# The table of taps of a gated convolution stored in 8 transfers of 16 rows instead of 16 transfers of 8 rows

## The chip, the cores and the metric

The kernel runs on the 8 cores of one Trainium2 chip, one program for all. Each core has its own engines: TensorE (PE), VectorE (DVE), ScalarE (ACT), GpSimd (POOL) and SyncE (SP), which issues most of the DMA transfers, and 16 DMA engines that carry them. The metric is the device time of the slowest core in microseconds. Each core works on one half of one of four images and the cores exchange nothing.

## The reference

The input `x` is 4 images of 128 x 128 pixels with 128 channels. A channel norm is followed by two 7 x 7 circular depthwise convolutions (written with FFTs), which gate a scan of 8 steps; a 128 x 128 projection and a residual follow, then a norm, a router that picks 2 of 8 experts for each pixel, the experts' 128 x 128 products, and a second residual.

```python
gate_B = sigmoid(ifft_real(gB_f[None] * x_f))
b_spatial = ifft_real(B_f[None] * x_f)
a_t = a_spatial * gate_A          # a_spatial is A's taps: non-zero in one 7 x 7 corner
b_t = b_spatial * gate_B
...
log_h = heinsen_scan_log(log_coeffs, log_values)
h_final = jnp.exp(log_h[-1])
return h_final @ W_out + b_out
...
x = x + conv(_ln_c(x)); t = x as tokens
t = t + ffn(_ln_t(t))             # softmax router, top 2 of 8 experts
```

## The kernel before, in words

**Stages.** (1) Norm: a core's 160 blocks of 8 x 8 pixels with their halo are normalised in `LN_STEPS` = 20 steps of 8 blocks, on 112 partitions. `ln_load(k)` (L378 to L382) brings step k's 448 KB into one of `XB` = 6 buffers, as soon as step k - 6 has been read by ACT (`ln_xa`) and DVE (`ln_xc`). DVE takes the statistics of step k + 3 (`ln_stat`, L892) while it scales step k (`ln_apply`, L924) and writes the low halves of step k - 2 (`ln_low`, L932); ACT scales the rest of step k's blocks (L645) and writes the high halves (L653). (2) Convolution: for each of 128 channels, in 16 chunks of 8, PE multiplies the normalised pixels `XN` with a Toeplitz matrix of the channel's taps `toep` (L1157). It begins when all 20 steps of the norm are done (`ln_hi`, `ln_lo`, L1138 and L1139) and the chunk's `toep` has landed. (3) The scan in closed form, projection, router and experts, 16 steps of 4 tiles.

**The table.** DVE makes the taps of all channels in the SBUF tile `table`, one channel to a partition, each with 2 x 21 cells of 68 fp16 numbers (136 bytes). SP writes it to the DRAM tensor `tap_table`, laid out as [chunk n of 16][s of 2][j of 21][channel c in the chunk, 8][68], and `toep_load` (L391 to L401) reads it back, shifted, as Toeplitz matrices.

**SP's order**, which sets when all of this is issued (L403 to L419): loads 0 to 10, then at each k from `TABLE_STEP` = 11 on one `ln_load(k)` followed by four `table_store`s (k = 11 to 14) or, once `table_out` says that all stores have landed, by one `toep_load` of two transfers (k = 15 to 19); then the remaining `toep_load`s. SP works in order: what stands behind a blocked issue or a wait isn't issued. A `table_store(n)` takes the 8 partitions of chunk n, whose cells lie side by side in one chunk of `tap_table`. Work between the engines is ordered by semaphores; nothing is scheduled at run time.

Of the kernel before, what the change touches and what calls it, by code (L numbers as in the profile page):

```python
# [36 lines left out]
def metaformer_half_image(nc, xb, xt, xcorner, A_kernel, B_kernel, gate_A_kernel, gate_B_kernel, W_out, b_out,  # L37
# [24 lines left out]
    CH = 8  # L62
    CHUNKS = C // CH
    TB = 4
    WG = 2
# [9 lines left out]
    with ctx:  # L75
# [6 lines left out]
        def sem(name):  # L82
            return ctx.enter_context(nc.semaphore(name))
# [39 lines left out]
        table = wk[:, 0:NS * JT * ROW // 2].bitcast(f16).rearrange("p (s j n i) -> p s j n i", s=NS, j=JT, n=CELL)  # L123
# [102 lines left out]
        tbl = nc.dram_tensor("tap_table", [CHUNKS, NS, JT, CH, ROW], f16).ap()  # L226
# [29 lines left out]
        table_out = sem("table_out")  # L256
# [68 lines left out]
        def wait_from_one(eng, s, value):  # L325

            if value > 0:
                eng.wait_ge(s, value)

        NW_IN = 6  # L330
        TABLE_OUTS = CHUNKS
        CORNER_STEPS = [q for q in range(Q) if q * R // BH > BW - 1 - KS]
        PREP_ALL = 19
        CORNER_TURN = 12
# [1 line left out]
        TABLE_STEP, SETUP_STEPS = 11, 8  # L336
# [39 lines left out]
        @block.sync  # L376
        def _(sp):
            def ln_load(k):  # L378

                wait_from_one(sp, ln_xa, k - XB + 1)  # L380
                wait_from_one(sp, ln_xc, k - XB + 1)
                sp.dma_start(xload[:, k % XB], xb[:, k * LNB:(k + 1) * LNB]).then_inc(x_in[k % XB], 16)  # L382

            for k in range(XB):
                ln_load(k)

            def table_store(n):
                src = table[n * CH:(n + 1) * CH].rearrange("p s j n i -> p (s j) (n i)")
                sp.dma_start(tbl[n].rearrange("s j c x -> c (s j) x"), src).then_inc(table_out, 16)  # L389

            def toep_load(n, g):  # L391

                wait_from_one(sp, conv_done, n - TB + 1)

                w0, w1 = J0 - (g + 1) * GW + 1, J0 - g * GW + KS
                for s in range(NS):
                    src = bass.AP(tensor=tbl.tensor, offset=((n * NS + s) * JT + w0 + g * GW) * CH * ROW,
                                  ap=[[CH * ROW, w1 - w0], [1, SH], [1, RUN]])
                    row = s * HALO_W * SH
                    dst = toep[row + w0 * SH:row + w1 * SH, n % TB, g * GW:(g + 1) * GW]  # L400
                    sp.dma_start(dst.rearrange("p w c x -> p (w c x)")[:, 0:RUN], src).then_inc(toep_in[n % TB], 16)  # L401

            stored, loaded = 0, 0  # L403
            for k in range(XB, LN_STEPS):
                ln_load(k)
                if k >= TABLE_STEP and stored < TABLE_OUTS:
                    if stored == 0:
                        sp.wait_ge(table_ready, 2 * NS)
                    for n in range(stored, min(stored + 4, TABLE_OUTS)):
                        table_store(n)  # L410
                    stored += 4
                elif k >= TABLE_STEP and loaded < TB * WG:
                    if loaded == 0:
                        sp.wait_ge(table_out, 16 * TABLE_OUTS)
                        sp.wait_ge(toep_zero, TB)
                    toep_load(*divmod(loaded, WG))
                    loaded += 1
            for n in range(loaded, CHUNKS * WG):
                toep_load(*divmod(n, WG))  # L419


            sp.wait_ge(conv_done, CHUNKS)
            for k in range(XLOADS):
                sp.dma_start(xin[:, k * LSTEPS:(k + 1) * LSTEPS],
                             xt[:, k * LSTEPS * R:(k + 1) * LSTEPS * R].rearrange("p (s r) c -> p s r c", r=R))\
                  .then_inc(x2_in[k], 16)
            for n in range(Q):
                sp.wait_ge(out_ready, n + 1)
                sp.dma_start(out[:, n * R:(n + 1) * R], outs[:, n % OD]).then_inc(out_sent[n % OD], 16)
            for k in range(OD):  # L430
                sp.wait_ge(out_sent[k], 16 * len(range(k, Q, OD)))
# [815 lines left out]
def build_program():  # L1247
    nc = bass.Bass("TRN2", target_bir_lowering=False)
    f32 = mybir.dt.float32

    def given(name, shape):
        return nc.dram_tensor(name, shape, f32, kind="ExternalInput").ap()

    taps = [C, KS, KS]
    args = [given("xb", [KP, RB * WB, C]), given("xt", [NBLK, NPX, C]),
            given("xcorner", [CORNER_H * CORNER_W, C]), given("A_kernel", taps), given("B_kernel", taps),
            given("gate_A_kernel", taps), given("gate_B_kernel", taps), given("W_out", [C, C]),
            given("b_out", [C]), given("router_w", [C, E]), given("router_b", [E]),
            given("expert_w", [E, C, C]), given("expert_b", [E, C])]
    args.append(nc.dram_tensor("y", [NBLK, NPX, C], f32, kind="ExternalOutput").ap())  # L1260
    metaformer_half_image(nc, *args)
    return nc
# [49 lines left out]
```

## Time and profile before

| | us |
|---|---|
| median of 3 runs | 374.19 (372.78 to 376.63) |
| the profiled execution | 375.74 |
| span of its slowest core (7), first to last instruction | 373.7 |
| spans of cores 0 to 6 | 363.7, 368.5, 367.9, 366.6, 368.9, 367.7, 372.9 |
| busy on core 7: PE, DVE, ACT, POOL | 201.8, 299.8, 274.8, 192.9 |

The profile is one execution. Busy time is the time in which an engine executes; the chain is the sequence of work and waits that ended last, followed back from the last instruction. SPq is SyncE's own queue: the time that it spends issuing a transfer. A releaser in square brackets or behind `<-` is what ended an engine's idle time. The DMA share is the mean over the 16 DMA engines of the time in which their packets were under way.

### The profile page before, as it was taken

To read this page: it belongs to the slowest core of one execution; us is meant where nothing else is said; L and a number is where in the kernel's file an instruction comes from. 1 tells how busy PE (TensorE), PEld (TensorE's weight loads), DVE (VectorE), ACT (ScalarE), POOL (GpSimd) and SP (SyncE) were. 2 spreads that over 40 slices of the span, in tenths; PEclk is the share of its full clock that TensorE was granted. 3 is DMA by queue.
4 is the path that set the end of the run, shared out by engine and by line. 5 is a ranking of instruction groups with operands and counts; after the bars stand their busy time and mean duration, and the time that the engine had idled before them with its cause. 6 is when DMAs were issued, how large, how long until landed. Compare 5 with 4: busy or idle time off the path is not lost.

```text
span 373.7 us, 9096 instructions; the slowest of 8 cores (363.7 to 373.7 us)
## 1 busy us (share of the span) xinstructions
PE 201.8 (54%) x2085; PEld 141.5 (38%) x2085; DVE 299.8 (80%) x1160; ACT 274.8 (74%) x726; POOL 192.9 (52%) x331
## 2 busy tenths in 40 slices
PE   0000000000000799999248798888888888777781
PEld 0000000000000799999146665445555544333220
DVE  2598997456999258888944879999999999999872
ACT  1299999664898058878824979889899888876661
POOL 8300000000299998920260136777777777667784
PEclk9999999999999999999755989999999999999997
DMA  7933275747720056663580000000000000000001
GB/s 185 201 107 99 58 96 84 77 60 192 193 113 0 7 186 198 204 210 107 171 278 0 3 1 3 31 30 31 29 29 31 32 30 30 30 31 29 30 35 50
DMA packets 17651, 30.91 MB, mean 83 GB/s; under 512 B 8169, under 2 KB 9727, under 8 KB 17599
## 3 DMA queue, kind: packets, MB, share of 16 engines
q1 hardware_dynamic: 14720, 29.43, 29.6%
q10 hardware_dynamic: 2879, 0.92, 1.3%
q8 instruction: 17, 0.28, 0.3%
q14 instruction: 35, 0.29, 0.3%
HBM read 25.41 MB, written 4.93 MB: 81 GB/s over the span
## 4 chain that ended last, share of the span: by engine, by line
PE 30%; DVE 27%; issue 20%; SPq 8%; ACT 4%; ACTq 4%; DMA 2%; DVEq 1%; POOL 1%; POOLq 0%
PE PS L1157 15%; DVE work L1098 9%; SPq L389 7%; PE PS L1183 5%; DVE stats L892 4%; PE PS L1231 3%; DMA hs<-xb 2%; PE PS L1233 2%; PE PS L1232 2%; DVE mi L1064 2%; DVE XN L932 2%; ACTq L618 1%; PE PS L1165 1%; ACT work L750 1%; ACTq L626 1%
## 5 line engine op out<-in xcount | busy, mean ns | idle before, releaser
L750 ACT ACTIVATE work<-PS,wsel 128x128 f32<-128x128 f32 x256 | 83.9, 370 | 16.5 <-PE PS L1233 15.2
L1098 DVE SCALAR_TENSOR_TENSOR work<-PS,wsel,work 128x128 f32<-128x128 f32 x256 | 83.2, 339 | 8.4 <-PE PS L1233 3.7
L1157 PE MATMUL PS<-toep,XN 112*128 112x48 f16 (+1 forms) x1152 | 55.6, 214 | 43.1 <-DVE XN L932 43.1
L1157 PEld LDWEIGHTS PS<-toep,XN 112*128 112x128 f16 x1152 | 55.4, 102 | 43.4 <-issue 43.4
L1231 PE MATMUL PS<-weh,XN 128*128 128x512 f16 x128 | 48.3, 378 | 23.2 <-DVE work L1098 21.6
L892 DVE BATCH_NORM_STATS2 stats<-hs 112x6 f32<-112x128 f32 x160 | 32.8, 277 | 21.3 <-DMA hs<-xb 21.0
L1233 PE MATMUL PS<-weh,XN 128*128 128x512 f16 x128 | 48.4, 378 | 0.0
L1232 PE MATMUL PS<-wel,XN 128*128 128x512 f16 x128 | 48.4, 378 | 0.0
L457 POOL MEMSET cga<- 128x49 f32 x1 | 0.2, 191 | 87.6 <-ACT cxT L678 87.6
L553 POOL TENSOR_TENSOR work<-work 128x512 f32<-128x512 f32 x32 | 40.6, 1268 | 3.4 <-ACT work L750 3.3
L645 ACT ACTIVATE hs<-hs,nmr,rstd 112x128 f32<-112x128 f32 x84 | 33.7, 481 | 7.4 <-DVE XN L932 7.1
L1231 PEld LDWEIGHTS PS<-weh,XN 128*128 128x128 f16 x128 | 12.4, 96 | 44.1 <-issue 36.4
L768 ACT ACTIVATE work<-XN,nmr,rstd 128x128 f32<-128x128 f32 x64 | 27.8, 496 | 1.2 <-DVE nmr L1035 1.1
L653 ACT ACTIVATE XN<-hs 112x1024 f16<-112x1024 f32 x14 | 27.1, 1934 | 1.2 <-DVE hs L924 1.1
L1133 PE MATMUL PS<-identf,work 91*128 91x91 f32 x2 | 0.5, 372 | 49.9 <-DVE work L882 49.9
L1183 PE MATMUL PS<-wf,work 128*128 128x128 f32 x128 | 27.4, 340 | 0.0
L932 DVE TENSOR_TENSOR XN<-hs,XN 112x1024 f16<-112x1024 f32 x14 | 26.9, 1924 | 0.4 <-ACT XN L653 0.4
L685 ACT ACTIVATE work<-PS,sc 128x512 f32<-128x512 f32 x16 | 11.0, 689 | 20.0 <-PE PS L1157 20.0
L560 POOL TENSOR_TENSOR work<-work 128x256 f32<-128x256 f32 x32 | 23.2, 724 | 4.4 <-POOL work L553 4.1
L1183 PEld LDWEIGHTS PS<-wf,work 128*128 128x128 f32 x128 | 22.8, 222 | 2.5
L473 POOL TENSOR_TENSOR cga<-cga,prod 128x49 f32<-128x49 f32 x49 | 21.1, 430 | 0.2
L565 POOL TENSOR_TENSOR work<-work 128x512 f32<-128x512 f32 x16 | 20.3, 1266 | 0.4 <-POOL work L560 0.4
(143 smaller groups left out, 569.2 us busy)
## 6 DMA issues: line engine op xcount, KB each, us to landing
toep<-tap_table SPq DMA_DIRECT2D x64, 169.8 KB
hs<-xb SPq DMA_DIRECT2D x20, 448.0 KB, 7.7
XN<-xt SPq DMA_DIRECT2D x8, 512.0 KB, 9.2
y<-work SPq DMA_DIRECT2D x16, 256.0 KB, 2.1
tap_table<-work SPq DMA_DIRECT2D x16, 44.6 KB
raw<-expert_w ACTq DMA_DIRECT2D x1, 512.0 KB
work<-xcorner ACTq DMA_DIRECT2D x1, 91.0 KB
raw<-W_out ACTq DMA_DIRECT2D x1, 64.0 KB
```

The costliest lines, as they stand in the source:

```text
L553: g.tensor_tensor(two[:, :, 0:2 * C], two[:, :, 0:2 * C], two[:, :, 2 * C:4 * C], ALU.add).then_inc(sum_a, 1)
L645: ins = a.activation(xns[k % NBUF][:, b], xload[:, k % XB, b], ACT.Identity, scale=rstd[0:KP, k % 4, b:b + 1], bias=nmr[0:KP, k % 4, b:b + 1])
L750: ins = a.activation(ys[:, r, e * C:(e + 1) * C], PY[2 * (r % 2) + 1][:, e * C:(e + 1) * C], ACT.Copy, scale=wsel[:, n % TD, r, HALF + e:H ...
L768: ins = a.activation(xc[:, n % 2, r], x1[:, n, r], ACT.Identity, scale=rstd[:, n % 4, r:r + 1], bias=nmr[:, n % 2, r:r + 1])
L892: ins = v.bn_stats(stats[0:KP, k % 2, b], xload[:, k % XB, b])
L932: v.tensor_tensor(view[:, :, 1], xns[k % NBUF].rearrange("p b c -> p c b"), view[:, :, 0], ALU.subtract).then_inc(ln_lo, 1)
L1098: v.scalar_tensor_tensor(out=acc[:, n % OD, r], in0=PY[2 * (r % 2)][:, e * C:(e + 1) * C], scalar=wsel[:, n % TD, r, e:e + 1], in1=acc[:, ...
L1157: ins = p.matmul(into[:, :, :, lo:hi], XN[:, c, xl, s * WB:s * WB + NBLK], taps[:, :, :, u:u + hi - lo, wl], start=t == 0, stop=t == len(t ...
L1183: ins = p.matmul(PW[:, r], hT[:, r], wf[:, :], start=False, stop=True)
L1231: p.matmul(bank, hi, wh[s], start=True, stop=False)
L1232: p.matmul(bank, hi, wl[s], start=False, stop=False)
L1233: ins = p.matmul(bank, lo, wh[s], start=False, stop=True)
```

## The change

`table_store(c)` takes channel c of every chunk: partitions c, c + 8, ..., c + 120, which are 16 rows, and writes them to place c of each chunk. Eight of them write the whole table. Four are issued at k = 11 and four at k = 12; k = 13 has its `ln_load` alone; the wait for `table_out` and the first `toep_load` stand at k = 14, behind `ln_load(14)`. The pieces are the same 5376 (128 channels x 42 cells) of 136 bytes to the same addresses.

```diff
-            def table_store(n):
-                src = table[n * CH:(n + 1) * CH].rearrange("p s j n i -> p (s j) (n i)")
-                sp.dma_start(tbl[n].rearrange("s j c x -> c (s j) x"), src).then_inc(table_out, 16)
+            def table_store(c):
+
+                src = table[c::CH].rearrange("p s j n i -> p (s j) (n i)")
+                sp.dma_start(tbl[:, :, :, c].rearrange("n s j x -> n (s j) x"), src).then_inc(table_out, 16)
...
-            stored, loaded = 0, 0
+            loaded = 0
             for k in range(XB, LN_STEPS):
                 ln_load(k)
-                if k >= TABLE_STEP and stored < TABLE_OUTS:
-                    if stored == 0:
+                if TABLE_STEP <= k < TABLE_STEP + 2:
+                    if k == TABLE_STEP:
                         sp.wait_ge(table_ready, 2 * NS)
-                    for n in range(stored, min(stored + 4, TABLE_OUTS)):
-                        table_store(n)
-                    stored += 4
-                elif k >= TABLE_STEP and loaded < TB * WG:
+                    for c in range((k - TABLE_STEP) * CH // 2, (k - TABLE_STEP + 1) * CH // 2):
+                        table_store(c)
+                elif k > TABLE_STEP + 2 and loaded < TB * WG:
                     if loaded == 0:
-                        sp.wait_ge(table_out, 16 * TABLE_OUTS)
+                        sp.wait_ge(table_out, 16 * CH)
                         sp.wait_ge(toep_zero, TB)
                     toep_load(*divmod(loaded, WG))
                     loaded += 1
```

SP's program before, from the last of loads 0 to 11 on (`hs<-xb` is `ln_load`, `tap_table<-work` a `table_store`, `toep<-tap_table` the transfers of a `toep_load`; behind the names stands the shape as the transfer carries it at its destination):

```order
L382 DMA hs<-xb 112x1024 x12
L389 DMA tap_table<-work 8x42x68 x4
L382 DMA hs<-xb 112x1024
L389 DMA tap_table<-work 8x42x68 x4
L382 DMA hs<-xb 112x1024
L389 DMA tap_table<-work 8x42x68 x4
L382 DMA hs<-xb 112x1024
L389 DMA tap_table<-work 8x42x68 x4
L382 DMA hs<-xb 112x1024
L401 DMA toep<-tap_table 40x1x2173 x2
L382 DMA hs<-xb 112x1024
```

Four stores stand between each two of loads 11 to 15, and the Toeplitz loads begin behind load 15.

The same place of SP's program after the change:

```order
L381 DMA hs<-xb 112x1024 x12
L389 DMA tap_table<-work 672x1x68 x4
L381 DMA hs<-xb 112x1024
L389 DMA tap_table<-work 672x1x68 x4
L381 DMA hs<-xb 112x1024 x2
L401 DMA toep<-tap_table 40x1x2173 x2
L381 DMA hs<-xb 112x1024
```

The stores stand between loads 11, 12 and 13 alone, each has twice the pieces, loads 13 and 14 are neighbours, and the Toeplitz loads begin behind load 14. No other engine's instructions change.

## Rows read from the trace of the kernel before

**Rows 1.** Spans and granted clock of the cores.
```profile
core 6: 372.9 us, clock 0.958
core 7: 373.7 us, clock 0.958
```

**Rows 2.** The page, part 4: the chain that ended last, by line.
```profile
PE PS L1157 15%; DVE work L1098 9%; SPq L389 7%; PE PS L1183 5%; DVE stats L892 4%; PE PS L1231 3%; DMA hs<-xb 2%; PE PS L1233 2%; PE PS L1232 2%; DVE mi L1064 2%; DVE XN L932 2%; ACTq L618 1%; PE PS L1165 1%; ACT work L750 1%; ACTq L626 1%
```

**Rows 3.** Core 7's chain in order of time, 44 to 90 us: start, us, what.
```profile
53.39 5.61 SPq L389
...
70.55 4.25 SPq L389
...
74.95 8.94 DMA hs<-xb
```

**Rows 4.** DVE, core 7: start, us, instruction, [idle before <-releaser].
```profile
59.21 1.65 DVE L892 BATCH_NORM_STATS2 stats<-hs 112x6 f32<-112x128 f32 x8
...
67.83 1.64 DVE L892 BATCH_NORM_STATS2 stats<-hs 112x6 f32<-112x128 f32 x8 [4.26 <-DMA hs<-xb]
...
75.18 1.64 DVE L892 BATCH_NORM_STATS2 stats<-hs 112x6 f32<-112x128 f32 x8 [3.01 <-DMA hs<-xb]
...
83.98 1.64 DVE L892 BATCH_NORM_STATS2 stats<-hs 112x6 f32<-112x128 f32 x8 [3.91 <-DMA hs<-xb]
...
91.70 1.64 DVE L892 BATCH_NORM_STATS2 stats<-hs 112x6 f32<-112x128 f32 x8 [3.38 <-DMA hs<-xb]
...
105.34 1.63 DVE L892 BATCH_NORM_STATS2 stats<-hs 112x6 f32<-112x128 f32 x8
```

**Rows 5.** PE, core 7, from 90 us: the convolution's start and what released it.
```profile
123.86 55.56 PE L1157 MATMUL PS<-toep,XN 112*128 112x128 f16 x1152 [43.11 <-DVE XN L932]
```

**Rows 6.** SPq, core 7, in order of time.
```profile
45.56 3.82 SPq L389 DMA_DIRECT2D tap_table<-work  x4
49.52 0.41 SPq L382 DMA_DIRECT2D hs<-xb  x1
49.98 9.03 SPq L389 DMA_DIRECT2D tap_table<-work  x4
59.15 0.39 SPq L382 DMA_DIRECT2D hs<-xb  x1
...
85.62 0.45 SPq L382 DMA_DIRECT2D hs<-xb  x1
```

**Rows 7.** The table's transfers: count, issue ns min/median/max.
```profile
L389 SPq DMA_DIRECT2D tap_table<-work x16: 445/1094/5614, 45.6 to 70.5; - x16
```

**Rows 8.** The load issued at 49.5 us, core 7: time to landing.
```profile
DMA to landing us min/median/max: 9.6/9.6/9.6
```

**Rows 9.** What SP's queue waited for, core 7, 40 to 110 us.
```profile
SPq L414 <- DMA tap_table<-work: 8.4, 1, 8.4
```

**Rows 10.** The page, part 6: DMA issues, KB each, us to landing.
```profile
toep<-tap_table SPq DMA_DIRECT2D x64, 169.8 KB
hs<-xb SPq DMA_DIRECT2D x20, 448.0 KB, 7.7
```

**Rows 11.** Stretches, core 7: busy times by engine, clock, DMA share, GB/s.
```profile
54.00:58.00 4.00, 0.00 (x0) 0.00 (x0) 3.90 (x15) 4.00 (x10) 0.00 (x0) 1.00 0.42 48
...
90.00:94.00 4.00, 0.00 (x0) 0.00 (x0) 2.30 (x10) 2.10 (x3) 0.00 (x0) 1.00 0.96 249
```

**Rows 12.** DVE, core 6: the same line as in rows 4.
```profile
62.30 1.65 DVE L892 BATCH_NORM_STATS2 stats<-hs 112x6 f32<-112x128 f32 x8 [3.18 <-DMA hs<-xb]
70.69 1.65 DVE L892 BATCH_NORM_STATS2 stats<-hs 112x6 f32<-112x128 f32 x8 [4.04 <-DMA hs<-xb]
79.29 1.64 DVE L892 BATCH_NORM_STATS2 stats<-hs 112x6 f32<-112x128 f32 x8 [4.25 <-DMA hs<-xb]
85.67 1.64 DVE L892 BATCH_NORM_STATS2 stats<-hs 112x6 f32<-112x128 f32 x8 [1.50 <-DMA hs<-xb]
91.48 1.65 DVE L892 BATCH_NORM_STATS2 stats<-hs 112x6 f32<-112x128 f32 x8 [1.46 <-DMA hs<-xb]
```

More of the change, by code:

```diff
@@ L330, in metaformer_half_image @@
         NW_IN = 6
-        TABLE_OUTS = CHUNKS
         CORNER_STEPS = [q for q in range(Q) if q * R // BH > BW - 1 - KS]
```

## The prediction

> **What bounds the kernel now.** I read the spans of the cores first: the time is that of core 7 with 373.7 us, and core 6 is just behind with 372.9 [rows 1]. So whatever is changed has to help both. The chain of waits by line comes next [rows 2]: beside the compute lines, SP's queue stands in it with 7% at L389, the table store, and the loads `hs<-xb` with 2%. That is unusual, since issuing a transfer is not work that anything should wait for. The chain in order of time [rows 3] shows where: between 53 and 84 us the longest pieces are single stores that took 5.61, 4.23 (one more of this kind stands between them) and 4.25 us to issue, and then a load of 8.94 us. DVE in the same stretch [rows 4] shows whom it hurts: the statistics of steps 13, 14, 15 and 16 begin 4.26, 3.01, 3.91 and 3.38 us late, each released by a load. These are 14.56 us in all, and DVE has no other idle time of that size there. The convolution starts at 123.86, released by the last of DVE's norm work L932 [rows 5], and not by the taps, which came later than the loads in SP's order but earlier than the norm's end. So a microsecond less waiting for loads 13 to 16 is a microsecond off the start of everything behind it.
>
> Why the loads are late can be read from SP's queue [rows 6]. The first four stores issue in 3.82 us, the next four in 9.03 us, and load 13 can only go behind them, at 59.15, while its buffer had been free for some time. The stores' issue times run from 445 ns to 5614 ns with a median of 1094 [rows 7]. A program that writes the same shape each time and takes 445 ns once and 5614 another time isn't bound by the writing of the order; the queue is full and takes what the DMA engines drain. Once issued, load 12 takes 9.6 us to land [rows 8], load 13 lands by 67.83 (8.7 us), load 14 by 75.18, load 15 by 83.98. SP then waited 8.4 us for the last store [rows 9], so the table was down when load 15 was.
>
> **The price of four stores.** Loads 13 to 15 land at 67.83, 75.18 and 83.98, so a cycle of one load and four stores drains in (83.98 - 67.83) / 2 = 8.08 us. The load has 448 KB [rows 10], at 249 GB/s (what this core moved at a share of 0.96, [rows 11]) 1.84 us. Four stores are worth 6.2 us of draining.
>
> **How the change divides that.** What matters is whether those 6.2 us are a time for each DMA engine, or one for all. In the stretch 54 to 58 us SP stood in a blocked store, the queue was full and yet the DMA share was 0.42 [rows 11]: a full queue with most engines idle says that the work lay on a part of them. A store of before has 8 rows outermost, one of after 16 rows at the source and 672 pieces at the destination. I read this as 8 engines of 42 pieces each before and 16 engines of 42 each after. A store of after then costs an engine what a store of before cost it, and there are 8 instead of 16.
>
> The Trainium skill (DMA: Bandwidth & Descriptors, "Why a DMA increments its semaphore by 16 and not by 1") says that a transfer runs on the largest number of engines up to 16 that divides the slowest dimension of both its patterns. By that rule it is 8 before and 16 after (672 is 16 x 42); the share of 0.42 agrees.
>
> **Step by step on core 7.** (a) Loads 11 and 12 stand where they stood, behind none and behind four stores. Load 12 lands at 49.52 + 9.6 = 59.1, as before, just in time for 59.21: nothing. (b) Load 13 stands behind the second four. On each of the lower engines the queue ahead of it is the same as before, so it lands at 67.8 again and the wait of 4.26 stays. Where issuing twice the pieces is slower, the cover is that draining is slower still: at the best rate seen, 445 ns for 336 pieces, four stores of 672 cost 3.6 us, at the median 1094 ns twice that (8.8 us), against a cycle of 8 us. (c) Load 14 is issued right behind load 13 and not behind four more stores. It lands one load's time later, 67.8 + 1.8 = 69.6, and is wanted one step after 67.83. The step's length follows from [rows 4]: from 67.83 to 105.34 are 37.51 us for 6 steps, less waits of 3.01 + 3.91 + 3.38 = 10.30, so 4.53 a step. Wanted at 72.4: the 3.01 goes. (d) Load 15 stands behind the wait for the table and one `toep_load`. The table has landed with load 13, about 68; the load goes at about 69.7 and, with the 6.1 us that load 16 took behind Toeplitz transfers (85.62 to 91.70, [rows 6] and [rows 4]), lands at 75.8, wanted at 76.9: the 3.91 goes, with 1 us to spare. (e) Loads 16 to 19 alternate with one `toep_load` each, 448 + 2 x 169.8 = 788 KB [rows 10] or 807 thousand bytes in 4.53 us, 178 GB/s, under the 249 seen. The 3.38 goes. (f) What moves forward, the Toeplitz loads, the corner's turn on PE and ACT and GpSimd's taps behind it, hangs on the norm's steps and moves with them. No other engine becomes the bound: the last three steps in [rows 4] had no wait and took (105.34 - 91.70) / 3 = 4.55 us, so whichever engine paces an undisturbed step is in the 4.53. The convolution is paced by its own matmuls. Nothing behind 123.86 depends on absolute time, so the gain is carried to the end.
>
> Core 7 gains 10.3 us and would have 363.4. **Core 6 decides.** It waits for load 12 too (3.18), then 4.04, 4.25, 1.50 and 1.46 [rows 12]. The first two stay by (a) and (b), the last three go: 7.2 us. 372.9 - 7.2 = 365.7 us is the longest span, 8.0 under 373.7. The profiled execution took 375.74 with 2.0 around its span, and lies 1.55 over the median of 374.19, so the forecast is 367.7 for such an execution and 366.2 against the median: **366 us**.
>
> **The unknown.** No row shows a store on 16 engines. Call r the time that a piece costs an engine after, over that before. Load 13 then moves by 2 x 6.2 x (r - 1), on both cores, and the time of core 6 is 366.2 + 12.4 (r - 1) until all its waits are gone (14.43 us, r = 0.42, a floor of 359.0). The lower bound comes from the waits, the upper from r = 2, a drain that is one for all engines: +12.4. I take r = 1, since the row of a blocked stretch has idle engines in it.
>
> **Rivals.**
> - *The pieces drain faster as well* (r about 0.5). Before, 8 engines wrote neighbouring 136-byte pieces at one time, and read 8 neighbouring partitions. After, each engine is in a chunk of its own. If part of the 6.2 us was engines in each other's way, load 13 comes up to 6 us earlier. For it: one store took 445 ns and the first four 3.82 us, so the engines take such pieces faster while nothing has piled up. Against: nothing shows a conflict. Time: 366.2 - 6.2 = 360, floor 359.
> - *The drain is partly shared* (r about 1.4): 366.2 + 5 = 371. The convoy on all eight cores at once speaks for it.
> - *The drain is shared: slower.* If memory takes pieces of 136 bytes at one rate however many engines bring them, four stores of after cost 12.4 us. On core 6 load 12 comes 6.2 us later and load 13 12.4 us later, at 83.1, where the last three waits are worth 7.2: 5.2 us more, 379 us. It decides from r = 1 + 7.2 / 12.4 = 1.58 on. For it: the cores differ by 10 us in their spans with one program. Against: the idle engines in [rows 11].
> - *The wait for the table holds load 15.* It stands ahead of it now. At r = 1 it costs nothing (1 us to spare); each microsecond that the table lands later than 69 us is one of wait at step 15, up to the 3.91 of before: 370.
>
> The same page ("Specifications") says that pieces under 512 bytes make the DMA engine read and write back. The change leaves each piece at 136 bytes; if that is done engine by engine r stays 1, if memory is what it waits for this is the third rival with its 379 us. No row tells the two apart.
>
> **How the numbers follow.** Likeliest, r between 0.7 and 1.3 (362 to 370): 0.50. Faster drain (359 to 362): 0.18. Partly shared, or the table's wait (370 to 373): 0.17. Fully shared or worse (over 373.5): 0.12; the change doesn't reach the path: 0.03. The range goes from the floor to r = 1.5, 358.5 to 372.5, and leaves out about 2 in 10, most of it above. A measurement of this kernel tells 1% (3.7 us) from no change, so faster means under 370.4: 0.50 + 0.18 + 0.10; slower means over 377.9: 0.10; the rest, 0.12, lies within.
>
> **What would show it.** In the profile after: stores that issue in groups of four with only the last one long, about 8 us a group; load 13 landing at 67 to 68 us and load 14 within 2 to 3 us of it; one wait of about 4 us at L892 on core 7 and none behind it; the convolution starting at about 113.5; the DMA share near 0.8 or more while the stores drain. If load 13 lands before 64, the first rival holds; if load 12 lands after 63, the third; if step 15 waits while 14 doesn't, the fourth. The prediction fails where a store on 16 engines costs each of them over 1.5 times what it did, or where another core's waits are of another kind than those of 6 and 7.

## The result, and the profile after

The changed kernel is slower, by less than a per cent. 42 runs of each: median 378.0 us (375.3 to 387.2) against 375.7 us (371.9 to 382.7) before, ratio 1.0074 with a 95% interval of 1.0054 to 1.0094. (The medians are of all 42, the ratio leaves out executions in which the cores of one die ran longer at a lower granted clock.) The two profiled executions took nearly the same (375.69 after and 375.74 before), since the one of after is among the quickest of its kernel. So the loss shows in this pair in the mean of the cores and not in the longest span. The spans after:

```profile
core 0: 373.8 us, clock 0.958
core 1: 372.8 us, clock 0.959
core 2: 371.0 us, clock 0.960
core 3: 373.3 us, clock 0.959
...
core 6: 373.9 us, clock 0.964
core 7: 371.1 us, clock 0.973
```

The mean of the eight went from 368.7 to 372.3 us, and now no core is under 370.1. In this pair cores 0 and 3 moved most (363.7 and 366.6 before), but that is one execution of each: over 41 executions after and 25 of before that ran beside the experiments, the mean of every core is longer, by 0.1 to 2.7 us, and cores 0 and 3 are not special among them.

SP's queue after, on core 6, answers to [rows 6] (the lines of kernel.py have moved by one, so that L892 of before is L891 here):

```profile
45.75 3.39 SPq L389 DMA_DIRECT2D tap_table<-work  x4
49.62 0.33 SPq L381 DMA_DIRECT2D hs<-xb  x1
49.99 12.34 SPq L389 DMA_DIRECT2D tap_table<-work  x4
62.48 1.00 SPq L381 DMA_DIRECT2D hs<-xb  x2
77.36 1.73 SPq L401 DMA_DIRECT2D toep<-tap_table  x2
```

The order is as drawn: four stores, load 12, four stores, loads 13 and 14. But the second four need 12.34 us to issue, where 9.03 were needed for four small ones, and SP then waits for the table (us in total, times, longest):

```profile
SPq L413 <- DMA tap_table<-work: 13.8, 1, 13.8
```

What DVE sees, on core 6 (first two rows) and on core 7 (last two), against [rows 12] and [rows 4]:

```profile
64.62 1.65 DVE L891 BATCH_NORM_STATS2 stats<-hs 112x6 f32<-112x128 f32 x8 [5.35 <-DMA hs<-xb]
77.79 1.64 DVE L891 BATCH_NORM_STATS2 stats<-hs 112x6 f32<-112x128 f32 x8 [8.82 <-DMA hs<-xb]
```

```profile
70.20 1.65 DVE L891 BATCH_NORM_STATS2 stats<-hs 112x6 f32<-112x128 f32 x8 [10.15 <-DMA hs<-xb]
79.53 1.65 DVE L891 BATCH_NORM_STATS2 stats<-hs 112x6 f32<-112x128 f32 x8 [4.99 <-DMA hs<-xb]
```

Only two waits are left, for loads 12 and 13; those for loads 14 to 16 are gone on every core, as forecast. But the two have grown until they are worth as much as the five or four before: 14.17 us on core 6 (14.43 before), 15.14 on core 7 (14.56 before). On core 0 they are 15.12, where 9.02 had been lost. Over the eight cores the waits for loads went from a mean of 12 us (9.0 to 14.6) to 14.5 (12.7 to 15.1), and the convolution's start from a mean of 120.8 us to 123.4; core 2 alone starts it earlier, by 1.8 us. The start on core 6 (123.12 before), on core 0 (117.23 before) and on core 7 (123.86 before):

```profile
123.11 32.41 PE L1156 MATMUL PS<-toep,XN 112*128 112x128 f16 x648 [35.44 <-DVE XN L931]
```

```profile
124.08 25.08 PE L1156 MATMUL PS<-toep,XN 112*128 112x128 f16 x504 [35.50 <-DVE XN L931]
```

```profile
124.78 55.82 PE L1156 MATMUL PS<-toep,XN 112*128 112x128 f16 x1152 [35.38 <-DVE XN L931]
```

And the DMA engines, in the stretches 46 to 60 and 60 to 80 us, first before (core 7), then after (core 6); the last two numbers are the DMA share and GB/s:

```profile
46.00:60.00 14.00, 0.00 (x0) 0.00 (x0) 13.42 (x52) 14.00 (x30) 0.00 (x0) 1.00 0.68 89
60.00:80.00 20.00, 0.00 (x0) 0.00 (x0) 12.73 (x47) 13.98 (x31) 0.00 (x0) 1.00 0.73 86
```

```profile
46.00:60.00 14.00, 0.00 (x0) 0.00 (x0) 12.83 (x49) 14.00 (x31) 0.00 (x0) 1.00 1.29 94
60.00:80.00 20.00, 0.00 (x0) 0.00 (x0) 6.56 (x26) 8.52 (x19) 0.00 (x0) 1.00 1.03 72
```

This is the core of it. The share rose from 0.68 to 1.29 in the first stretch and from 0.73 to 1.03 in the second (packets overlap in an engine, so it can pass 1), and the bytes moved didn't rise with it. Each piece of the table is one packet of 136 bytes, so its record in the trace can be read by itself: a piece was under way for a mean of 35 ns before (core 7) and 65 ns after (core 6), and over all cores for 39 and 82 ns. While any piece was under way, 7.9 were on average before and 18.1 after, and yet the time with at least one under way was nearly the same, 26 us and 24 us. Twice as many pieces are carried at once, and each takes twice as long.

Where they begin to take long can be seen behind the first four stores of the changed kernel (core 6):

```profile
48.00:50.00 2.00, 0.00 (x0) 0.00 (x0) 1.83 (x7) 2.00 (x4) 0.00 (x0) 1.00 1.14 163
50.00:52.00 2.00, 0.00 (x0) 0.00 (x0) 2.00 (x10) 2.00 (x7) 0.00 (x0) 1.00 1.86 29
```

In the first 2 us 1944 pieces start, of 17 ns each; in the next 2 us 364, of 153 ns each. The share goes up from 1.14 to 1.86 while the rate falls from 163 to 29 GB/s. The engines can carry such pieces fast, and then hold them and wait; it looks as if something behind them took a burst and was then full, which is inferred from these counts.

The pages count the same number of packets in SP's queue for both kernels, with more time in them after (the last number, a share of 16 engines' span):

```profile
q1 hardware_dynamic: 14720, 29.43, 29.6%
```

```profile
q1 hardware_dynamic: 14720, 29.43, 34.4%
```

### The profile page after: what moved, and what is told of

Read it like the earlier page. It is cut to its first block, busy times and chain, and to the rows that moved or that the text cites. A ratio compares the mean times of both kernels' runs of the same rounds, so it can differ in the third digit from the quotient of the medians.

```text
span 373.9 us, 9088 instructions; the slowest of 8 cores (370.1 to 373.9 us)
## 1 busy us (share of the span) xinstructions
PE 201.6 (54%) x2085; PEld 140.2 (38%) x2085; DVE 299.3 (80%) x1160; ACT 274.4 (73%) x726; POOL 190.7 (51%) x331
## 4 chain that ended last, share of the span: by engine, by line
DVE 28%; PE 24%; issue 22%; SPq 8%; DMA 6%; ACT 4%; ACTq 4%; DVEq 2%; POOL 1%; POOLq 0%
DVE work L1097 9%; PE PS L1156 9%; DVE stats L891 5%; SPq L401 4%; PE PS L1182 4%; DMA hs<-xb 4%; SPq L389 3%; PE PS L1230 3%; PE PS L1232 2%; PE PS L1231 2%; DMA toep<-tap_table 2%; DVE mi L1063 2%; DVE XN L931 2%; ACTq L617 1%; ACTq L625 1%
## 5 line engine op out<-in xcount | busy, mean ns | idle before, releaser
L1156 PE MATMUL PS<-toep,XN 112*128 112x48 f16 (+1 forms) x1152 | 57.1, 215 | 36.8 <-DVE XN L931 35.4
L891 DVE BATCH_NORM_STATS2 stats<-hs 112x6 f32<-112x128 f32 x160 | 32.8, 277 | 20.2 <-DMA hs<-xb 20.1
L1230 PEld LDWEIGHTS PS<-weh,XN 128*128 128x128 f16 x128 | 12.4, 96 | 44.3 <-issue 36.6
L1182 PE MATMUL PS<-wf,work 128*128 128x128 f32 x128 | 25.8, 326 | 0.0
L1182 PEld LDWEIGHTS PS<-wf,work 128*128 128x128 f32 x128 | 21.5, 211 | 2.2
## 6 DMA issues: line engine op xcount, KB each, us to landing
tap_table<-work SPq DMA_DIRECT2D x8, 89.2 KB, 15.1
```

Of the source, the lines that this page charges most:

```text
L891: ins = v.bn_stats(stats[0:KP, k % 2, b], xload[:, k % XB, b])
L1156: ins = p.matmul(into[:, :, :, lo:hi], XN[:, c, xl, s * WB:s * WB + NBLK], taps[:, :, :, u:u + hi - lo, wl], start=t == 0, stop=t == len(t ...
L1182: ins = p.matmul(PW[:, r], hT[:, r], wf[:, :], start=False, stop=True)
L1230: p.matmul(bank, hi, wh[s], start=True, stop=False)
```

## The experiments

The runs are called e1 to e13. Times are medians beside runs of the kernel before on the same chip, which had medians of 376.2, 378.0 and 377.4 us in three groups of runs (e1 to e4, e5 to e8, e9 to e12); the one beside e13 took 372.0. Groups are not compared with each other by their times, but by what each gained over its own runs of before. The line of the statistics is L890 to L903, depending on how many lines a run adds.

### The shape alone and the order alone

The change does two things, so each was done alone. First the shape (e1):

```diff
-                if TABLE_STEP <= k < TABLE_STEP + 2:
+                if TABLE_STEP <= k < TABLE_STEP + 4:
...
-                    for c in range((k - TABLE_STEP) * CH // 2, (k - TABLE_STEP + 1) * CH // 2):
+                    for c in range((k - TABLE_STEP) * CH // 4, (k - TABLE_STEP + 1) * CH // 4):
...
-                elif k > TABLE_STEP + 2 and loaded < TB * WG:
+                elif k > TABLE_STEP + 3 and loaded < TB * WG:
```

> The new shape (16 rows that lie 8 apart) in the order of before: two stores behind each of loads 11 to 14, the Toeplitz loads from load 15 on. Theory shared drain (5376 pieces of 136 bytes take some 30 us together, however many engines carry them and wherever they go): loads 13 to 16 come as late as before, waits at L892 of about 14 us in steps 13 to 16 on the late cores, time within 1 us of before. Theory scattered writes (pieces of one transfer that lie in 16 chunks of DRAM drain slower than 8 neighbours): waits grow to 17 us or more, 2 to 4 us slower than before. My forecast's theory (a time for each engine): the waits halve, 5 us or more faster.

Measured: 373.65 us, ratio 0.9951 (0.9916 to 0.9986). Half a per cent faster than before. Core 4, its slowest, lost 11.6 us for loads:

```profile
DVE stats L891 <- DMA hs<-xb: 11.6, 3, 4.5
```

Neither 5 us faster nor slower: the shape is worth about 2 us of the time, a little more than a shared drain was expected to allow and far less than a time for each engine.

Then the order (e2):

```diff
-            def table_store(c):
-
-                src = table[c::CH].rearrange("p s j n i -> p (s j) (n i)")
-                sp.dma_start(tbl[:, :, :, c].rearrange("n s j x -> n (s j) x"), src).then_inc(table_out, 16)
+            def table_store(n):
+                src = table[n * CH:(n + 1) * CH].rearrange("p s j n i -> p (s j) (n i)")
+                sp.dma_start(tbl[n].rearrange("s j c x -> c (s j) x"), src).then_inc(table_out, 16)
...
-                    for c in range((k - TABLE_STEP) * CH // 2, (k - TABLE_STEP + 1) * CH // 2):
+                    for c in range((k - TABLE_STEP) * CHUNKS // 2, (k - TABLE_STEP + 1) * CHUNKS // 2):
...
-                        sp.wait_ge(table_out, 16 * CH)
+                        sp.wait_ge(table_out, 16 * CHUNKS)
```

> The old shape (16 transfers of 8 neighbouring rows) in the new order: eight stores behind load 11, eight behind load 12, load 13 and 14 together, the Toeplitz loads from load 14 on. Shared drain: load 12 is 6 us later than before, loads 13 and 14 land together at 76 to 78 us, and the time is that of the changed kernel, 2 to 3 us over before. Scattered writes: the order is harmless, within 1 us of before or a little faster. A time for each engine (8 of them at work): load 13 lands at about 83, 5 us slower.

Measured: 381.02 us, ratio 1.0161 (1.0097 to 1.0225), slower than the changed kernel too. On core 5 the convolution begins at 125.48, and the two waits for loads are 16.0 us:

```profile
DVE stats L890 <- DMA hs<-xb: 16.0, 2, 9.3
```

So the order is what costs: 5 to 6 us if done alone. The better shape gives some of it back, and the two together leave the 2 to 3 us of the result. This run by itself doesn't choose between the theories: its time is what a time for each engine foretold (5 us slower), while load 13 was waited for up to 80.23 us on this core and between 75.7 and 84.2 on the eight, between the 76 to 78 of a shared drain and the 83 of the other. What speaks against a time for each engine is e1, and that the table takes as long with 8 engines as with 16: from the first store's issue to the first Toeplitz load are 31.2 us here (core 5) and 31.6 us in the changed kernel (core 6). A table that needs its 31 us anyway delays the loads less in four portions of four small stores, of which load 12 stands behind the first, than in two portions of eight.

### Rows that lie 8 apart, on 8 engines

Run e3, the kernel before with other rows in each store:

```diff
-                src = table[n * CH:(n + 1) * CH].rearrange("p s j n i -> p (s j) (n i)")
-                sp.dma_start(tbl[n].rearrange("s j c x -> c (s j) x"), src).then_inc(table_out, 16)
+                h, c = divmod(n, CH)
+                src = table[h * 64 + c:(h + 1) * 64:CH].rearrange("p s j n i -> p (s j) (n i)")
+                sp.dma_start(tbl[h * 8:(h + 1) * 8, :, :, c].rearrange("n s j x -> n (s j) x"), src)\
+                  .then_inc(table_out, 16)
```

> 16 transfers of 8 rows as before, in the order of before, but the 8 rows lie 8 apart, so that each engine writes in a chunk of its own. Shared drain: within 1 us of before. Scattered writes: 2 to 4 us slower. Neighbours in each other's way: 3 us or more faster.

Measured: 372.32 us, ratio 0.9887 (0.9830 to 0.9944). That is 4 us faster, what was expected if neighbours stand in each other's way, the mechanism of the prediction's first rival. The gain of the new shape is there with 16 transfers of 8 rows as well, so it seems to come from rows that lie apart, and not from 16 rows at a time. It rests on four executions, its interval and that of the shape alone overlap, and why rows that lie apart are better wasn't looked into. The table is no more than a little quicker by it: there was some piece under way for 24 us here, against 26 before.

### What the pieces cost in all

Run e4, the changed kernel with the table in one transfer:

```diff
-                src = table[c::CH].rearrange("p s j n i -> p (s j) (n i)")
-                sp.dma_start(tbl[:, :, :, c].rearrange("n s j x -> n (s j) x"), src).then_inc(table_out, 16)
+                src = table.rearrange("p s j n i -> p (s j n i)")
+                dst = tbl.rearrange("n s j c x -> (n s j c x)").rearrange("(p x) -> p x", p=128)
+                sp.dma_start(dst, src).then_inc(table_out, 16)
...
-                    for c in range((k - TABLE_STEP) * CH // 2, (k - TABLE_STEP + 1) * CH // 2):
+                    for c in range(1 if k == TABLE_STEP else 0):
...
-                        sp.wait_ge(table_out, 16 * CH)
+                        sp.wait_ge(table_out, 16)
```

> The table is written in one transfer of 128 rows of 5712 bytes at load 11 instead of 5376 pieces of 136 bytes (the same bytes in another layout, so the taps that are read back are not those of the kernel). Everything else is as in the changed kernel. All theories that put the waits down to the small pieces: table landed within 5 us of its issue, no wait for loads 12 to 16, convolution starts at about 109 to 110 us, 12 to 15 us faster than either kernel. If the loads are late for another reason (memory shared by the cores, their own order): waits at L891 stay above 5 us and the gain is under 8 us.

Measured: 364.38 us, ratio 0.9694 (0.9653 to 0.9736). The same 714 KB landed 6.3 us after their issue, DVE waited for no load, and on core 3 the convolution began at 110.00:

```profile
tap_table<-work SPq DMA_DIRECT2D x1, 714.0 KB, 6.3
```

```profile
110.00 20.22 PE L1157 MATMUL PS<-toep,XN 112*128 112x128 f16 x392 [36.68 <-DVE XN L932]
```

This settles the frame of the forecast: late loads cost 13 to 14 us ahead of the convolution on the slowest cores (123.86 before on core 7), and what is saved there is carried to the end. The mean start over the eight cores is 110.0 against 120.8 before, 10.8 us earlier, and the time fell by 11.8. The bytes held up no load; cut into 5376 pieces they did.

### A third of the pieces

Run e5, the changed kernel with stores of 14 of the 42 cells:

```diff
+            def zero_table():
+
+                sp.wait_ge(toep_zero, 1)
+                dst = tbl.rearrange("n s j c x -> (n s j c x)").rearrange("(p x) -> p x", p=KP)
+                src = toep[:, 0].rearrange("p w c x -> p (w c x)")[:, 0:CHUNKS * NS * JT * CH * ROW // KP]
+                sp.dma_start(dst, src).then_inc(table_blank, 16)
...
-                src = table[c::CH].rearrange("p s j n i -> p (s j) (n i)")
-                sp.dma_start(tbl[:, :, :, c].rearrange("n s j x -> n (s j) x"), src).then_inc(table_out, 16)
+                sp.wait_ge(table_blank, 16)
+                src = table[c::CH, :, J0:J0 + KS].rearrange("p s j n i -> p s j (n i)")
+                for s in range(NS):
+                    sp.dma_start(tbl[:, s, J0:J0 + KS, c], src[:, s]).then_inc(table_out, 16)
...
+                if k == XB:
+                    zero_table()
...
-                        sp.wait_ge(table_out, 16 * CH)
+                        sp.wait_ge(table_out, 16 * CH * NS)
```

> Dose. Of the 42 cells of a channel only 14 hold taps, the others are zero. Here SP fills the whole DRAM table with zeros behind load 6 (one transfer of 112 rows of 6528 bytes) and the stores of the changed kernel write only the 14 cells, 1792 pieces of 136 bytes instead of 5376, in 16 transfers with the order of the changed kernel (four channels behind load 11, four behind load 12, loads 13 and 14 together). Shared drain at a price for each piece (28 us / 5376 = 5.2 ns): the pieces drain in about 9 to 10 us instead of 25 to 28, loads 12 and 13 land by 56 and 62 us, no wait over 2 us, convolution starts at 110 to 111 us, 11 to 13 us faster than before. If the price hangs on the transfers (16 of them, 2 us each) or on the bytes of the table and not on the pieces: the waits stay above 8 us.

Measured: 364.66 us, ratio 0.9637 (0.9553 to 0.9721). DVE waited for one load on each core, 2.4 us on core 5 and 0.3 to 1.7 on the others, and the convolution began at 112.09 on core 5. The stores landed a median of 4.4 us after their issue:

```profile
tap_table<-work SPq DMA_DIRECT2D x16, 14.9 KB, 4.4
```

The price goes with the pieces, and not with the transfers, of which there were 16 here too. It falls by more than the third: with 896 pieces at a time instead of 2688, a piece was under way for 14 ns in the mean, as short as in the first 2 us of the changed kernel. The order of the changed kernel is nearly harmless once the pieces are few.

### Which pieces are dear

The next five runs write the eight stores of the changed kernel to a DRAM tensor of their own, and differ only in the length of a piece and in where it begins. The table that is read back is filled by one transfer of long rows. Here with `WIDTH = 68`, pieces of 136 bytes (e6):

```diff
+        WIDTH = 68
+        apart = nc.dram_tensor("apart", [CHUNKS, NS, JT, CH, 128], f16).ap()
...
+                if c == 0:
+                    src = table.rearrange("p s j n i -> p (s j n i)")
+                    dst = tbl.rearrange("n s j c x -> (n s j c x)").rearrange("(p x) -> p x", p=128)
+                    sp.dma_start(dst, src).then_inc(table_out, 16)
-                src = table[c::CH].rearrange("p s j n i -> p (s j) (n i)")
-                sp.dma_start(tbl[:, :, :, c].rearrange("n s j x -> n (s j) x"), src).then_inc(table_out, 16)
+                src = table[c::CH].rearrange("p s j n i -> p (s j) (n i)")[:, :, 0:WIDTH]
+                sp.dma_start(apart[:, :, :, c, 0:WIDTH].rearrange("n s j x -> n (s j) x"), src).then_inc(table_out, 16)
...
-                        sp.wait_ge(table_out, 16 * CH)
+                        sp.wait_ge(table_out, 16 * (CH + 1))
```

> What about a piece costs so much: one transfer of long rows fills the table that is read back (so the taps are not those of the kernel), and the eight stores of the changed kernel go, in its order, to another DRAM tensor whose cells are 256 bytes apart, so that each piece of 136 bytes begins at a multiple of 256 and no two pieces touch the same 64 bytes. If pieces cost because neighbours share memory lines: drained in under 15 us, loads 13 and 14 land by 65 us. If it is a price of a small write as such: drained in 25 to 30 us, loads 13 and 14 land together at 75 to 79 us, as in the changed kernel.

One execution: 374.73 us. Convolution at 123.47 on core 7, and 14.4 us of waits for loads:

```profile
DVE stats L898 <- DMA hs<-xb: 14.4, 2, 10.6
```

```profile
apart<-work SPq DMA_DIRECT2D x8, 89.2 KB, 13.5
```

Far enough apart to share nothing, pieces of 136 bytes are nearly as slow as in the changed kernel (13.5 us to landing against 15.1).

With `WIDTH = 64`, pieces of 128 bytes (e7):

> The same with pieces of 128 bytes at multiples of 256 instead of 136: no piece ends inside a line of 64 bytes. If the partly written last line is what costs: at least a third quicker than the one with 136. If it is a price of a small write as such: the same within 2 us.

One execution: 362.81 us, no wait for a load, convolution at 110.33 on core 7, and the stores landed a median of 4.9 us after issue instead of 13.5:

```profile
apart<-work SPq DMA_DIRECT2D x8, 84.0 KB, 4.9
```

Eight bytes less in a piece, at the same places, with the same number of pieces, and 12 us are gone. The expectation of at least a third quicker was met; its line of 64 bytes was a guess, which the next two runs test.

With `WIDTH = 48`, pieces of 96 bytes (e11):

> As the run with 128 bytes at multiples of 256 in a tensor apart, with 96 bytes a piece (the taps read back are again not those of the kernel). If the line whose part-writing costs has 32 bytes: drained in 8 us. If it has 64: 96 bytes leave half a line, drained in about 20 us as with 136, with waits of 10 us and more.

One execution: 362.77 us, the convolution at 110.98 on core 5, a median of 4.5 us to landing:

```profile
apart<-work SPq DMA_DIRECT2D x8, 63.0 KB, 4.5
```

96 bytes are three times 32 and one and a half times 64, so whatever is dear about 136 bytes isn't a part of 64. That leaves units of 32 and of 16 bytes, and with `WIDTH = 56` a piece is 112 bytes, 7 x 16 and 3.5 x 32 (e13):

> As the runs with 128, 96 and 136 bytes at multiples of 256 in a tensor apart, with 112 bytes a piece, which is 7 x 16 and 3.5 x 32 (the taps read back are not those of the kernel). If the unit whose part-writing is dear has 16 bytes: 4.5 to 5 us to landing, no waits for loads, about 363 us. If it has 32: 12 to 14 us to landing, waits of 10 us and more, about 374 us.

One execution: 373.1 us, where the kernel before took 372.0 on the same chip. The stores landed a median of 12.8 us after issue and core 7 waited 10.6 us for loads:

```profile
apart<-work SPq DMA_DIRECT2D x8, 73.5 KB, 12.8
```

```profile
DVE stats L898 <- DMA hs<-xb: 10.6, 2, 7.9
```

Nearly as dear as 136. Of the units that could make 96 and 128 cheap, only 32 bytes makes 112 dear: 96 and 128 are whole numbers of it, 112 leaves 16 bytes over and 136 leaves 8.

With `WIDTH = 64` and 136 bytes from piece to piece (e12):

```diff
-        apart = nc.dram_tensor("apart", [CHUNKS, NS, JT, CH, 128], f16).ap()
+        apart = nc.dram_tensor("apart", [CHUNKS, NS, JT, CH, 68], f16).ap()
```

> Pieces of 128 bytes as in that run, but 136 bytes apart, so that most begin and end inside a line (the taps read back are again not those of the kernel). If the price is that of lines written in part: as slow as the changed kernel, 22 to 28 us of draining and loads 13 and 14 at 72 to 78 us. If it is the length of 136 that is bad: 8 us.

One execution: 385.89 us, the slowest of all. Convolution at 130.16 on core 7:

```profile
apart<-work SPq DMA_DIRECT2D x8, 84.0 KB, 21.2
```

```profile
DVE stats L898 <- DMA hs<-xb: 20.4, 2, 14.7
```

The same 128 bytes, three in four of them begun inside a stretch of 32 (136 is 4 x 32 + 8), took 21.2 us to land where they had taken 4.9. Length isn't the price; a unit written in part is, and here most pieces have one at each end. Neighbouring pieces, which belong to different stores, share such a unit here, as they do in the changed kernel. That isn't needed for the price, as e6 shows, but what it adds was not separated.

### One store behind each load

Run e8, the changed kernel in another order:

```diff
-                if TABLE_STEP <= k < TABLE_STEP + 2:
+                if TABLE_STEP <= k < TABLE_STEP + 8:
...
-                    for c in range((k - TABLE_STEP) * CH // 2, (k - TABLE_STEP + 1) * CH // 2):
+                    for c in range((k - TABLE_STEP) * CH // 8, (k - TABLE_STEP + 1) * CH // 8):
...
-                elif k > TABLE_STEP + 2 and loaded < TB * WG:
+                elif k > TABLE_STEP + 7 and loaded < TB * WG:
```

> Order: the eight stores of the changed kernel one behind each of loads 11 to 18 instead of four behind 11 and four behind 12; the Toeplitz loads behind load 19. Shared drain with a queue in order: a load waits only for the 3.5 us of one store ahead of it and has three steps (13 us) of time, so no wait over 1 us at L891, convolution at 110 to 112 us unless the Toeplitz loads, which then begin at about 88 us, come late; 10 to 12 us faster than before. If small pieces slow the loads wherever they stand: waits of 8 us or more spread over steps 12 to 19, the time within 3 us of before.

Measured: 367.81 us, ratio 0.9718 (0.9639 to 0.9797). The dear pieces are all there, and yet core 1, its slowest, waited for loads only 3.1 us, and the convolution began at 113.23:

```profile
DVE stats L891 <- DMA hs<-xb: 3.1, 3, 1.6
```

The longest wait was 1.6 us, a little over the 1 us expected. The pieces of one store went out at 15 ns each on that core, as in the first 2 us behind the four stores of the changed kernel, although a store still took a median of 10.8 us to land. A load that has three steps of time can wait behind one store, but not behind four.

### Whole units in the kernel itself

A cell has 17 places of 4 numbers. The 17th is always zero, and so is the first place of the next cell, so 16 places do: 128 bytes at multiples of 128. In the changed kernel (e9):

```diff
-    JT, IT = HALO_W + BW - 1, NU + SH - 1
+    JT, IT = HALO_W + BW - 1, 16
...
-    RUN = GW * CH * ROW - (SH - 1)
+    RUNS = [GW * CH * ROW - (SH - 2), GW * CH * ROW - (SH - 1)]
...
-                                  ap=[[CH * ROW, w1 - w0], [1, SH], [1, RUN]])
+                                  ap=[[CH * ROW, w1 - w0], [1, SH], [1, RUNS[s]]])
...
-                    sp.dma_start(dst.rearrange("p w c x -> p (w c x)")[:, 0:RUN], src).then_inc(toep_in[n % TB], 16)
+                    sp.dma_start(dst.rearrange("p w c x -> p (w c x)")[:, 0:RUNS[s]], src).then_inc(toep_in[n % TB], 16)
```

> The changed kernel with cells of 64 fp16 numbers in place of 68 (16 places in place of 17; the 17th was always zero, and the next cell begins with a zero), so that each piece is 128 bytes at a multiple of 128 and no line is written in part. It computes what the reference asks for. If a partly written line is the price: the table drains in about 8 us, no wait over 1 us at L891, convolution at about 110 us, 11 to 14 us faster than before. If what helped in the runs with a tensor apart was the distance between pieces: drained in over 18 us and waits as in the changed kernel.

Measured: 362.48 us, ratio 0.9571 (0.9501 to 0.9641), 15 us under the runs of before. The queue on core 5, and the stores' time to landing:

```profile
46.22 3.20 SPq L389 DMA_DIRECT2D tap_table<-work  x4
50.09 0.33 SPq L381 DMA_DIRECT2D hs<-xb  x1
50.46 3.71 SPq L389 DMA_DIRECT2D tap_table<-work  x4
```

```profile
tap_table<-work SPq DMA_DIRECT2D x8, 84.0 KB, 3.8
```

The second four issue in 3.71 us instead of 12.34. The convolution began at 110.65 there. That is where it began with long rows (110.00). The time fell a little further than there (4.3% against 3.1%), and the rest lies in the convolution: the Toeplitz matrices are 6% shorter as well, the mean of PE's products with them is 209 ns against 215 in the changed kernel, and from its first product to its last the convolution takes a mean of 53.7 us over the eight cores, against 56.5 with long rows and 56.5 in the changed kernel. So some 3 us of the 15 are not the price of the pieces. Why shorter matrices make the products shorter wasn't tried.

The same cells in the shape and order of before (e10):

> The kernel before (16 transfers of 8 neighbouring rows, its order) with the same cells of 128 bytes. With whole lines the step that failed in my forecast can be seen: if a store on 8 engines costs each of them twice what one on 16 does, four stores drain in about 5 us here, SP's fourth store of a group still takes 2 us or more to issue, but the loads are under 2 us late; conv at 110 to 113 us. If pieces of 8 neighbouring rows are slow for another reason, waits of 5 us or more stay.

Measured: 361.78 us, ratio 0.9563 (0.9505 to 0.9622). Its groups of four on core 3:

```profile
46.36 3.79 SPq L389 DMA_DIRECT2D tap_table<-work  x4
...
50.73 4.27 SPq L389 DMA_DIRECT2D tap_table<-work  x4
```

```profile
50.00:54.00 4.00, 0.00 (x0) 0.00 (x0) 3.83 (x14) 4.00 (x11) 0.00 (x0) 1.00 0.66 135
```

Here four stores of 336 pieces take as long to issue as four of 672 in e9 (3.20 and 3.71), whose stretch reads

```profile
50.00:54.00 4.00, 0.00 (x0) 0.00 (x0) 3.83 (x16) 4.00 (x11) 0.00 (x0) 1.00 0.86 175
```

The share of the pieces alone is 0.19 in the first and 0.39 in the second, and here GB/s rises with it. A piece is under way for 14 ns on 8 engines and 13 ns on 16, with 6.3 and 13.9 of them at a time, and the time with at least one under way is 12.4 us and 5.2 us. So the step of my forecast, a time for each engine and half the time for the table, holds with whole units, where it is worth nothing any more: neither version waits for a load on any core. Both take 4% less time than the kernel before.

## Why the prediction was wrong

**The bottleneck was right.** Late loads behind the stores cost what the forecast said, and the gain is carried to the end: with the pieces gone the convolution starts at 110, and the time falls by 3.1%.

**The order was read rightly, except for load 12.** Loads 14, 15 and 16 are no longer waited for on any core, and the wait for the table, which now stands ahead of load 15, delayed nothing that the norm wanted.

**The step that failed is r = 1**, "the time that a piece costs an engine after, over that before", and with it (a), that load 12 would land as before, and (b), that the queue ahead of load 13 would be the same for each engine. Load 12 was waited for up to 64.62 on core 6 and 70.20 on core 7 instead of 62.30 and 59.21. Load 13 came at 77.79 on core 6 and 79.53 on core 7 instead of 70.69 and 67.83: by the forecast's own 12.4 (r - 1) that is r = 1.57 and 1.94. Read from the pieces' own records it is about 2 (39 and 82 ns in the mean over the cores). The twice as many engines are real (7.9 pieces under way at a time against 18.1), and in e9 and e10 they do what I said. But while the pieces end inside a unit of 32 bytes, the whole table takes about the same time with 8 engines as with 16: something that all engines share sets the rate, and the engines wait for it together. The third rival ("the drain is shared") is what happened, with its sign and its two long waits; its size was too large, 379 us over a median of 374.2 or 1.3%, where 0.74% was measured. It had 12 chances in 100. On core 6 its point of decision, r = 1.58, was met almost exactly, and that core came out even (14.43 us of waits before, 14.17 after). What the sum left out are the other cores, on which I had put no number: those that had waited little before (9.0 to 9.8 us on cores 0, 1 and 3) wait 14.4 to 15.1 after, and begin the convolution 4.6 to 6.9 us later.

**Why I chose wrongly.** I took the share of 0.42 in a blocked stretch for the table's stores on half of the engines. It is not: by the packets in that stretch (54 to 58 us, core 7), 46 rows of 4096 bytes of load 12 make up 0.415 of the share, at 577 ns each, where such a row takes 236 ns in the stretch 90 to 94 us, and only 30 pieces of the table started in the 4 us. SP was blocked, the engines were idle, and the pieces stood still all the same. Idle engines in a blocked stretch therefore speak for a limit behind the engines, and I counted them against it. Another row among those shown bears on it. 448 KB of loads took 1.84 us at the rate of [rows 11], and four stores with 178 KB took 6.2 us. I took that for the price of many small pieces on few engines. The one row in which small pieces went fast, a store issued in 445 ns, I used for the first rival and for the cost of issuing, and not against my price; the bounds r = 0.42 and r = 2 deserved more equal chances than I gave them.

The Trainium skill (DMA: Bandwidth & Descriptors, "Specifications") says that pieces under 512 bytes make the DMA engine read and write back. The runs don't draw the line there: 96 and 128 bytes at whole multiples of 32 landed in 4.5 and 4.9 us, 112 and 136 bytes from such a multiple in 12.8 and 13.5, and 128 bytes off it in 21.2. By the rule on the number of engines that the prediction draws from the Trainium skill (DMA: Bandwidth & Descriptors, "Why a DMA increments its semaphore by 16 and not by 1") it is 8 before and 16 after. The trace agrees, with 7.9 and 18.1 pieces under way at a time, and so do e10 and e9 with 6.3 and 13.9; the 0.42 that I set beside the rule doesn't bear on it.

**What stays open.** Whether the shared rate is that of one core's path to memory, of the memory that two cores share, or of all; all eight cores wrote their tables at one time in every run, and it wasn't tried with fewer. The runs e6, e7, e11, e12 and e13 are single executions, and their differences, 10 us and more, have no interval. No run has pieces that all begin off a multiple of 32 bytes and end on one, so the beginning and the end of a piece were not priced apart. What makes a part unit dear, in the memory or on the way to it, wasn't looked into.

## What to carry to other kernels

In these runs a small write to DRAM was cheap where it began and ended at a multiple of 32 bytes (stores of 672 pieces landed in 3.8 to 4.9 us) and dear in large batches where it didn't (12.8 to 21.2 us); look at the byte length and the offset of the innermost run of every store before counting its engines, its transfers or its rows. A share of busy DMA engines tells who holds a packet, not what it waits for: to learn whether more engines would help, look whether GB/s rises with the share. And where cheap and dear transfers share a queue in order, the urgent ones belong behind one dear one each, not behind a batch: 3.1 us of waits in e8 against 14.2 in the changed kernel.

## What the runs showed that I had not expected

Eight bytes decide: 5376 pieces of 136 bytes cost 12 us of the kernel's time more than the same number of 128 bytes at the same places (374.73 and 362.81 us). And the loads of 4096-byte rows that stand behind such pieces in SP's queue suffer with them, though they write nothing to DRAM: load 12 was waited for up to 70.20 us on core 7, with 4 stores ahead of it that had issued in 3 us.
